# Fused layer on one core: where the first write's weights are prepared, and the place of head 0's maxima

**Trace summary.** The page is one execution under the profiler, slowest core; times in us unless marked ns, Lnnn a source line. Parts: engine busy times, 40 slices in busy tenths (PEclk is TensorE's granted clock), DMA queues, the critical chain, the costliest instruction groups (busy, mean ns, idle before and its releaser), DMA issues.

```text
span 2372.6 us, 34025 instructions
## 1 busy us (share of the span) xinstructions
PE 2216.8 (93%) x11560; PEld 1815.5 (77%) x11560; DVE 1344.3 (57%) x1747; ACT 1066.8 (45%) x1596; POOL 989.9 (42%) x613
## 2 busy tenths in 40 slices
PE   6899968899997999899999999998799999999999
PEld 4777745566666888788788899997678888888887
DVE  6778746677764788533333347767465265274322
ACT  3445425688885677731222346666322122132111
POOL 0111116799997777500000077773254154163110
PEclk9999977899998899899999999999899999999999
DMA  5787742333333665454553558887566466465442
GB/s 178 222 256 230 230 131 67 91 95 103 94 81 107 234 215 211 173 165 148 169 174 119 190 211 300 300 306 293 198 199 195 157 203 191 151 203 178 146 147 98
DMA packets 209204, 424.60 MB, mean 179 GB/s; under 512 B 16514, under 2 KB 132226, under 8 KB 182228
## 3 DMA queue, kind: packets, MB, share of 16 engines
q1 hardware_dynamic: 209108, 423.31, 54.9%
HBM read 284.31 MB, written 138.67 MB: 178 GB/s over the span
## 4 chain that ended last, share of the span: by engine, by line
PE 70%; DMA 9%; DVE 8%; issue 5%; ACT 4%; POOL 2%; SPq 1%; DVEq 0%; ACTq 0%; POOLq 0%
PE s_psF L2674 8%; PE s_psF L2675 8%; PE s_psF L2676 8%; PE s_m_psG L2300 7%; PE s_m_psU L2300 7%; PE s_psO L905 4%; PE s_w_psA L1884 4%; PE s_w_psB L1884 4%; PE s_psS L853 4%; DMA s_q_xc<-xP 4%; PE s_psX L882 3%; DVE s_a_mx L934 2%; PE s_w_psR L1386 2%; DMA s_f_q<-wq 2%; PE s_w_psT L1916 1%
## 5 line engine op out<-in xcount | busy, mean ns | idle before, releaser
L2674 PE MATMUL s_psF<-s_f_wh,s_f_xh 128*128 128x512 f32 x1024 | 401.2, 392 | 9.1 <-DVE s_f_wl L2563 4.7
L2676 PE MATMUL s_psF<-s_f_wh,s_f_xl 128*128 128x512 f32 x1024 | 400.2, 391 | 0.0
L1035 POOL TENSOR_TENSOR s_a_pl<-s_a_pf,s_a_ph 128x1024 fp32r<-128x1024 f32 x128 | 304.1, 2409 | 48.0 <-ACT s_a_pf L991 47.9
L2549 ACT ACTIVATE s_f_xh<-s_f_xl 128x2048 fp32r<-128x2048 f32 x64 | 122.7, 1917 | 389.4 <-PE s_psF L2676 325.0
L934 DVE TENSOR_REDUCE s_a_mx<-s_psS 128x1 f32<-128x512 f32 (+7 forms) x256 | 184.9, 753 | 112.5 <-PE s_psS L861 112.1
L2647 POOL TENSOR_TENSOR s_f_xb<-s_f_xb,s_f_fb 128x512 f32<-128x512 f32 x64 | 93.6, 1462 | 357.7 <-DMA s_f_xb<-x 339.3
L2674 PEld LDWEIGHTS s_psF<-s_f_wh,s_f_xh 128*128 128x128 f32 x1024 | 193.6, 189 | 52.0 <-DVE s_f_xl L2553 6.0
L2052 POOL TENSOR_TENSOR s_w_yl<-s_w_y,s_w_yh 128x1024 fp32r<-128x1024 f32 x32 | 76.1, 2402 | 370.0 <-ACT s_w_yh L1964 370.0
L2676 PEld LDWEIGHTS s_psF<-s_f_wh,s_f_xl 128*128 128x128 f32 x1024 | 193.2, 189 | 40.5
L2553 DVE TENSOR_TENSOR s_f_xl<-s_f_xl,s_f_xh 128x2048 fp32r<-128x2048 f32 x64 | 160.8, 2513 | 80.4 <-ACT s_f_xh L2549 80.4
L2675 PE MATMUL s_psF<-s_f_wl,s_f_xh 128*128 128x512 f32 x512 | 201.0, 393 | 0.0
(11 more groups left out here) (310 smaller groups left out, 5649.6 us busy)
## 6 DMA issues: line engine op xcount, KB each, us to landing
s_f_xl<-xnT SPq DMA_DIRECT2D x64, 1024.0 KB, 5.7
s_q_xt<-xT SPq DMA_DIRECT2D x16, 1024.0 KB, 7.7
s_q_xc<-xP SPq DMA_DIRECT2D x16, 1024.0 KB, 9.5
hsD<-s_q_hs SPq DMA_DIRECT2D x16, 1024.0 KB, 4.9
s_w_hin<-hsD SPq DMA_DIRECT2D x16, 1024.0 KB, 5.1
hs<-s_w_res SPq DMA_DIRECT2D x16, 1024.0 KB, 3.9
s_m_raw<-giT SPq DMA_DIRECT2D x32, 512.0 KB, 4.4
mlpT<-s_m_mo SPq DMA_DIRECT2D x64, 256.0 KB, 2.4
```

Source lines behind the costliest of these rows:

```text
L1035: pool.tensor_tensor(pl[:, r, cols], pf[:, j - 1], ph[:, r, cols], ALU.subtract).then_inc(pl_ok, 1)
L2674: pe.matmul(out[:], xh[:, u % 2, kt], high(c, kt), start=(kt == 0), stop=False)
L2676: mm = pe.matmul(out[:], xl[u % 3][:, kt], high(c, kt), start=False, stop=(kt == KD - 1))
```

**Old kernel.**

| what | before |
| --- | --- |
| median of three runs | 2362.2 us |
| the profiled execution's own time | 2374.69 us |
| its span | 2372.6 us, mean granted clock 0.958 |
| TensorE busy | 2216.8 us (93%) |
| VectorE busy | 1344.3 us (57%) |
| ScalarE busy | 1066.8 us (45%) |
| GpSimd busy | 989.9 us (42%) |
| chain that ended last | PE 70%, DMA 9%, DVE 8%, issue 5%, ACT 4%, POOL 2% |

**Computes.**

```python
def layer_forward(...):
    qkv_in = rat_read(hidden_states, attn_read_w, attn_read_g, attn_read_b, 3)   # read: einsum over 4, norm
    attn_out = attention(qkv_in, qkv_w, position_ids)        # 16 heads of 32, rope, causal softmax
    hidden_states = rat_write(hidden_states, attn_out, attn_wod_w, attn_wab_w, attn_wab_b, attn_du_w, attn_du_b)
    mlp_in = rat_read(hidden_states, mlp_read_w, mlp_read_g, mlp_read_b, 2)
    ...
    mlp_out = jax.nn.silu(gate) * up
    return rat_write(hidden_states, mlp_out, mlp_wod_w, mlp_wab_w, mlp_wab_b, mlp_du_w, mlp_du_b)
...
x = x + layer_forward(_layernorm(x), ...)
x = x + _L0_ffn_ref(_layernorm(x), weight_q, scale, zp, bias)
```

**Change tried.** All 512 rows of the first write's weights are loaded in two transfers of two blocks each (`w_raw0`, `w_raw1`), and the bias rows in a third (`w_braw`), from SyncE's queue among QKV's last stores. ScalarE rounds them, and makes two constants, right behind QKV's last step; GpSimd makes the low parts and the other constants ahead of its first head. VectorE keeps two small constants. Nothing of the preparation is left in attention's slots. VectorE takes four of the five groups of head 0's maxima ahead of the low parts of tile 15. The QKV tiles `q_qth` and `q_qtl` trade places with `q_ra`, `q_rb` and `q_qk`.

```diff
         qk = more("q_qk", [P, 2 * H])
-        qth = more("q_qth", [P, 2, KH, P], F32R)
-        qtl = more("q_qtl", [P, 2, KH, P], F32R)
         sb = shelf(nc, "s1_", zone["raw"], zone["end"])
         wraw = sb("q_wraw", [P, KH, O * H])
 
@@ -606,7 +606,7 @@
             weight_sums(pe)
             steps(pe, TILES, 3, 2, body)
...
             angles(dve)
-            steps(dve, TILES, 3, 2, body)
+            steps(dve, TILES, 3, 2, body, after=after)
...
-            if i == 3:
-                qkv["projected"](sp)
-
-        def sync(sp, late, after):
+
+        def sync(sp, after):
...
                           .then_inc(o_out[r], 16)
                     sp.dma_start(io["oS"][ds((s - 5).at(), 1), :], ot[2 * HD:VW, r, :]).then_inc(o_out[r], 16)
-                if s.reg is None:
-                    late(s.off)
             steps(sp, HEADS, LAST + 1, RING, body, LAST + 2, start=2, after=after)
...
-        def vector(dve, early, after):
-
-            def maxima(s, slot, g):
-                dve.wait_ge(s_mm, count(s, SG, g + 1))
-                if g == 0 and (s - 2).exists():
-                    dve.wait_ge(mt_mm, count(s - 2, 1, 1))
-                for qi, off in rows[g]:
-                    dve.tensor_reduce(mx[:, slot % 2, qi:qi + 1], psS[:, off:off + (qi + 1) * P], AX, ALU.max).then_inc(mx_ok, 1)
+        def maxima(dve, s, slot, g):
+            dve.wait_ge(s_mm, count(s, SG, g + 1))
+            if g == 0 and (s - 2).exists():
+                dve.wait_ge(mt_mm, count(s - 2, 1, 1))
+            for qi, off in rows[g]:
+                dve.tensor_reduce(mx[:, slot % 2, qi:qi + 1], psS[:, off:off + (qi + 1) * P], AX, ALU.max).then_inc(mx_ok, 1)
+
+        def vector_ahead(dve, i):
+            if i == 1:
+                for g in range(SG - 1):
+                    maxima(dve, Step(None, 0, HEADS), 0, g)
+
+        def vector(dve, after):
...
             def body(s, slot, live):
-                if s.reg is None:
-                    early(s.off)
-                if live(0):
-                    maxima(s, slot, 0)
+                if live(0) and not (s.reg is None and s.off == 0):
+                    maxima(dve, s, slot, 0)
                 if live(4):
                     evacuate(s - 4, slot % 2, 1)
-                if live(0):
-                    maxima(s, slot, 1)
+                if live(0) and not (s.reg is None and s.off == 0):
+                    maxima(dve, s, slot, 1)
                 if live(1):
                     dve.wait_ge(mt_hi, count(s - 1, 1, 1))
                     if (s - 2).exists():
@@ -963,16 +962,16 @@
                                              ALU.mult, ALU.subtract).then_inc(mt_lo, 1)
                 if live(2):
                     remainder(s, slot)
-                if live(0):
-                    maxima(s, slot, 2)
-                    maxima(s, slot, 3)
+                if live(0) and not (s.reg is None and s.off == 0):
+                    maxima(dve, s, slot, 2)
+                    maxima(dve, s, slot, 3)
                 if live(3):
                     evacuate(s - 3, (slot - 3) % 2, 0)
                 if live(0):
-                    maxima(s, slot, 4)
+                    maxima(dve, s, slot, 4)
             steps(dve, HEADS, LAST, RING, body, LAST + 2, after=after)
...
             def body(s, slot, live):
-                if s.reg is None:
-                    early(s.off)
+                if s.reg is None and s.off == 2:
+                    qkv["values_made"](act)
                 for j in range(PK):
                     if live(2):
                         exps(s, (slot - 2) % RING, j)
...
         def gpsimd(pool):
 
-            qkv["added"](pool, TILES)
 
             def body(s, slot, live):
...
-        wraw = shelf(nc, "s3_", zone["stage"], zone["end"])("w_raw", [P, NW])
+        wraw0 = shelf(nc, "s3_", zone["raw"] + 20 * 1024, zone["end"])("w_raw0", [P, 2, NW])
+        wraw1 = shelf(nc, "s3_", zone["raw"] + 8 * 1024, zone["end"])("w_raw1", [P, 2, NW])
+        braw = shelf(nc, "s3_", zone["raw"] + 13 * 1024 + 256, zone["end"])("w_braw", [P, NW])
...
-        AT = 2
-
-        def prepare_sync(sp, slot):
-
-            i = slot - AT
+
+        def prepare_sync(sp, i):
+
             if i == 0:
+                sp.dma_start(wraw0[:], io["wo1"][:, 0:2]).then_inc(w_in[0], 16)
+            if i == 2:
+                qkv["projected"](sp)
+                qkv["added"](sp, TILES)
+                sp.sem_inc(k["settled"], 1)
+                sp.dma_start(wraw1[:], io["wo1"][:, 2:4]).then_inc(w_in[1], 16)
                 sp.dma_start(rw[:], io["wr2"]).then_inc(rw_in, 16)
+                sp.dma_start(braw[:], io["bsm1"]).then_inc(small_in, 16)
                 sp.dma_start(du[:], io["du1"]).then_inc(small_in, 16)
                 sp.dma_start(gam[:], io["g2"]).then_inc(small_in, 16)
                 sp.dma_start(bet[:], io["b2"]).then_inc(small_in, 16)
-            if 0 <= i <= KH:
-                if i:
-                    sp.wait_ge(w_lo, i)
-                sp.dma_start(wraw[:], io["wo1"][:, i] if i < KH else io["bsm1"]).then_inc(w_in, 16)
-
-        def prepare_scalar(act, slot):
-            i = slot - AT - 1
-            if 0 <= i < KH:
-                act.wait_ge(w_in, 16 * (i + 1))
-                act.activation(wh[:, i], wraw[:], ACT.Copy).then_inc(w_hi, 1)
-
-        def constants(dve):
-            dve.memset(one_c[:], 1.0).then_inc(ready, 1)
-            dve.memset(eps_c[:], EPS).then_inc(ready, 1)
-            dve.memset(pa[:, :, 0:1], 1.0).then_inc(ready, 1)
-            dve.memset(spf[:, 0:HD], 0.0).then_inc(ready, 1)
+
+        def prepare_scalar(act):
+            act.wait_ge(prep, 2)
+            act.activation(c64[:], flat64[:], ACT.Copy).then_inc(ready, 1)
+            act.activation(pick[:].rearrange("h g (n d) -> h (g n) d", d=HD),
+                           spread(k["ident"][0:NH, 0:NH].unsqueeze(2), NH, NH, HD), ACT.Copy).then_inc(ready, 1)
+            for part, raw in enumerate((wraw0, wraw1)):
+                act.wait_ge(w_in[part], 16)
+                act.activation(wh[:, 2 * part:2 * part + 2], raw[:], ACT.Copy).then_inc(w_hi, 1)
+            act.wait_ge(small_in, 64)
+            act.activation(brow[:], braw[:], ACT.Copy).then_inc(w_hi, 1)
+
+        def prepare_vector(dve):
             dve.memset(flat64[:], 1.0 / 64).then_inc(prep, 1)
-            dve.tensor_copy(pick[:].rearrange("h g (n d) -> h (g n) d", d=HD),
-                            spread(k["ident"][0:NH, 0:NH].unsqueeze(2), NH, NH, HD)).then_inc(ready, 1)
             dve.tensor_reduce(m32[:], k["ident"][:].rearrange("p (c j) -> p j c", c=C), AX, ALU.max)\
                .then_inc(prep, 1)
-            dve.wait_ge(prep, 2)
-            dve.tensor_copy(c64[:], flat64[:]).then_inc(ready, 1)
-
-        def prepare_vector(dve, slot):
-            i = slot - AT - 1
-            if i == 0:
-                constants(dve)
-            if i == 1:
-                dve.wait_ge(rw_in, 16)
-                dve.wait_ge(prep, 2)
-                dve.tensor_tensor(spf[:, HD:].rearrange("p (t j) -> p t j", j=HD),
-                                  spread(rw[:].rearrange("p t o -> p (t o)").unsqueeze(2), P, KD * 2, HD),
-                                  spread(m32[:].unsqueeze(1), P, KD * 2, HD), ALU.mult).then_inc(prep, 1)
-            if 0 <= i < KH:
-                dve.wait_ge(w_hi, i + 1)
-                dve.tensor_tensor(wl[:, i], wraw[:], wh[:, i], ALU.subtract).then_inc(w_lo, 1)
-            if i == KH:
-                dve.wait_ge(w_in, 16 * (KH + 1))
-                dve.wait_ge(small_in, 48)
-                dve.tensor_copy(brow[:], wraw[:]).then_inc(prep, 1)
-                dve.wait_ge(prep, 4)
-                dve.tensor_tensor(brow[64:P, :], wraw[64:P, :], brow[64:P, :], ALU.subtract).then_inc(ready, 1)
+
+        def prepare_gpsimd(pool):
+            qkv["projected"](pool)
+            pool.memset(one_c[:], 1.0).then_inc(ready, 1)
+            pool.memset(eps_c[:], EPS).then_inc(ready, 1)
+            pool.memset(pa[:, :, 0:1], 1.0).then_inc(ready, 1)
+            pool.memset(spf[:, 0:HD], 0.0).then_inc(ready, 1)
+            pool.wait_ge(prep, 2)
+            pool.sem_inc(k["settled"], 1)
+            pool.wait_ge(rw_in, 16)
+            pool.tensor_tensor(spf[:, HD:].rearrange("p (t j) -> p t j", j=HD),
+                               spread(rw[:].rearrange("p t o -> p (t o)").unsqueeze(2), P, KD * 2, HD),
+                               spread(m32[:].unsqueeze(1), P, KD * 2, HD), ALU.mult).then_inc(ready, 1)
+            for part, raw in enumerate((wraw0, wraw1)):
+                pool.wait_ge(w_hi, part + 1)
+                pool.tensor_tensor(wl[:, 2 * part:2 * part + 2], raw[:], wh[:, 2 * part:2 * part + 2], ALU.subtract)\
+                    .then_inc(w_lo, 1)
+            pool.wait_ge(w_hi, 3)
+            pool.sem_inc(k["settled"], 1)
+            pool.wait_ge(w_lo, 2)
```

(51 more changed lines are left out.)

**Effect.** The kernel now needs 1.6% less time.

| | before | changed |
| --- | --- | --- |
| median of four runs each | 2366.59 us | 2328.11 us |
| all four | 2359.11 to 2373.65 | 2325.31 to 2332.54 |
| ratio, 95% interval | | 0.984, [0.9801, 0.9878] |
| profiled execution, its span | 2374.69, 2372.6 us | 2327.63, 2325.9 us |
| mean granted clock | 0.958 | 0.971 |

The changed kernel is 38.5 us faster by the medians; 31 us were forecast. Five later runs of it, on a chip where the kernel before took 2373.86 us, gave a ratio of 0.9829 [0.9796, 0.9863].

The account below looks back on a forecast made before the run. Between QKV and full attention, VectorE's maxima releasing TensorE's next scores were taken as the bound. Sum: 2362.2 - 4.8 (drain) - 27 (slots) + 1 (loads) = 2331 us, 8 times in 10 between 2321 and 2347.

Parts of the forecast that it names:

- The drain: End of QKV: with head 0's maxima first, TensorE's 6.42 us idle falls to 1.3 to 1.9; gain about 4.8 us.
- the low parts fit into VectorE's wait: End of QKV: tile 15's low parts, moved behind four groups of maxima, fit into VectorE's wait for the fifth group.
- The slots: Attention, head 2 to head 8: 98.4 us against 63.8 for six later heads; 27 us gained of a 34.5 us ceiling.
- about 20 us of gaps: Attention's slots 3 to 7: about 20 us gained from removing the gaps themselves, out of 27.
- clock and refilling: Attention's slots: without gaps TensorE should be granted more clock; 7 us for this and refilling, out of 27.
- the pipeline was still filling: First two of the six heads from head 2: pipeline still filling, one reason not all 34.5 us comes back.
- The added loads: End of QKV: 1.6 MB of loads, ahead of the first exps, cost 1 us for delayed stores.
- Everything behind attention only shifts: All stages after attention: they only move in time, with no gain or loss counted.
- The rival: Slots 3 to 7 keep 16 us each, loads delay tile 15's store; about 2365 us; any result within 1%: 0.31.

**Why the prediction was right, and which terms were mis-sized.**

The forecast was 2331 us against 2362.2, 31 us less; measured were 38.5 us less by the medians (2366.59 to 2328.11, ratio 0.984 [0.9801, 0.9878]), and the time of 2328.1 us lies in the range of 2321 to 2347. That the time came within 3 us is in part luck: the forecast started from 2362.2 us, and the kernel before, measured beside the changed one, took 4.4 us more, while the gain was 7.5 us larger than forecast. The main cause is the one named: VectorE's stops in the maxima loop of attention's slots 3 to 7. "Head 2 to head 8" below is the time from head 2's first maxima to head 8's, "inside" a head the time from its first maxima to the start of its last. When dummy reductions of about the same length (18.4 us in all) and waits in the same places for ScalarE were put back on VectorE alone, with all the real preparation still done early by ScalarE and GpSimd, the kernel took 2375.64 us beside 2376.08 for the kernel before (ratio 0.9995 [0.9974, 1.0017]), and head 2 to head 8 took 98.4 us, as before the change, and as against 67.9 with it.

- The drain, the end of QKV. The prediction had 4.8 us for taking head 0's maxima ahead of tile 15's low parts, because TensorE's idle time of 6.42 us would fall to that of the loop. It fell to 1.45 us. The first maxima came 4.5 us earlier and head 1's 5.6 us. The further 1 us lies inside head 0 (9.1 instead of 10.1 us): behind the short gap TensorE's next scores ran at full clock and not at half. With tile 15's low parts alone put back ahead of the maxima, head 1's came 5.2 us later, though that kernel's median was longer by more than this (some 13 us by its ratio to the kernel before, 0.9891 [0.9855, 0.9926]), which stays open. With this order as the only edit of the kernel before they came 5.6 us earlier, ratio 0.9968 [0.9941, 0.9995]. That the low parts fit into VectorE's wait held: they ran from 327.9 to 329.2 us, and 0.25 us of that wait was left.
- The slots, 27 of at most 34.5 us: measured 30.5. The prediction split this into about 20 us of gaps and 7 us of clock and refilling. Gaps between the heads gave 18.4 us (33.4 to 15.0). The mis-sized term is the clock: the time inside the heads fell from 65.0 to 52.9 us, 12.1 us. Heads 4 to 7 took 10.5 to 11.3 us inside before and 8.3 after, at a clock that fell to half at the gaps before the change and stayed at 1.00 after it. What did not come back of the 34.5, 4 us, lies nearly all in heads 2 and 3, which took 13.2 and 11.8 us where later ones take 10.7: the pipeline was still filling, as the prediction had it. With dummy work alone on VectorE the clock was 0.87 between 380 and 400 us and the inside of heads 2 to 7 grew by 8.9 us, with nothing added elsewhere.
- Of VectorE's two stops, put back into the changed kernel, the waits for ScalarE cost 3.4 us alone, the work 20.5 us alone, and both together 30.5 us. Of the 6.6 us more than the sum, 3.8 lie between the heads, where VectorE's own wait of some 1.15 us for the scores takes up part of either stop but only once of both, and 2.8 inside them, where the clock was lower.
- The added loads, 1 us: not seen on the path. ScalarE's rounding of tile 15 moved from 323.0 to 324.3 us, waiting for the store of tile 14 (QKV itself was 0.4 us later in this execution), and nothing on the path waited for that any more. GpSimd had finished the preparation 14 us before its first head.
- "Everything behind attention only shifts": this step failed in the profile, where the first write's stage took 215.5 us instead of 227.2. The same stage took 222.4 us when the identical changed kernel was run again, and 214.9 to 228.7 us over eight profiles in which no edit touched it, at a mean clock of 0.94 to 0.87. So at least part of that difference can be the execution's and not the change's. The repetition's ratio to the kernel before, 0.9829 [0.9796, 0.9863], does not rule out a lasting gain there; how much of the 2.4 us between 36.1 (to the last maxima) and 38.5 (the medians) is lasting stays open.
- The rival, that the loop alone keeps TensorE half idle and the clock at 0.5 through slots 3 to 7, did not come true, though the clock was at 0.50 until 360 us: it rose during slot 3 and was 1.00 from 370 us on.

**What to carry to other kernels.**

Work of no urgency that shares an in-order engine with a tight loop between two engines can cost more than its own time: here gaps of 18.4 us between the heads came with a further 12.1 us inside them, where TensorE's clock had fallen. Find an earlier stretch in which the engines that could do it are idle anyhow (two of them idled for over 10 us ahead of the first exps), and check by a dummy of the same length on the one engine whether its stop is the whole cause. Before a gain in a stage without an edit is believed, profile the identical kernel twice.

**What the runs showed of the hardware.**

TensorE's clock fell from its full level to half at gaps of very different length, in kernels with the same loop; one pair of matmuls, 0.56 us at full clock and 0.90 at half, shows the level behind the gap. It was at half behind gaps of 4.72 and 4.74 us (the kernel before) and of 3.39 us (head 0's maxima moved alone), where gaps of 3.07 and 3.04 us had ended at full clock. With dummy work alone on VectorE it was at half behind a gap of 3.02 us, and it was at half 3.2 us behind the end of one of 2.24 us. In head 0 of the changed kernel it fell between 324 and 325 us, amid gaps of 1.45, 1.25 and 1.05 us. So a gap's length alone does not give the level; what does stays open here. The Trainium skill, "TensorE: Matmul & The Clock Gate", section "What's actually happening", states that the array's clock is gated by how busy the engine has lately been, and the traces agree as far as this: the pair's durations are those of two levels, and each of these falls came with idle time.

VectorE's subtraction of 128 x 632 took 0.80 us while GpSimd idled and up to 2.97 us beside it. In the kernel before (GpSimd's timeline) the subtraction began at 399.80 us, at the moment when GpSimd began the last of three subtractions of about 2.35 us each (402.10 - 2.35 = 399.75); that one ended at 402.1 us, VectorE's at 402.77, 0.7 us later, and GpSimd's next, of 0.68 us elsewhere, took 1.25:

```profile
395.08 7.02 POOL L1035 TENSOR_TENSOR s_a_pl<-s_a_pf,s_a_ph 128x1024 fp32r<-128x1024 f32 x3 [0.46 <-ACT s_a_pf L991]
402.06 1.25 POOL L1029 TENSOR_TENSOR s_a_vs<-v_sb,s_a_vs 128x256 fp32r<-128x256 f32 x1
```

By these times VectorE's operation with two SBUF inputs stood behind GpSimd's until that was done. The Trainium skill, "SBUF — State Buffer", section "SBUF: two separate sides", says of the pair of ports that the two engines share, and that a VectorE operation with two SBUF inputs contends for with a GpSimd operation that reads SBUF, that whichever starts first "gets the pair for the whole instruction; the other fully blocks". The trace agrees. The maxima, which read PSUM, kept their 1.2 us (1024 columns) beside a busy GpSimd throughout.
